# x times two of the four weights moved from row 0 to rows 1 and 2, and v2 made earlier

### What is the reference?

```python
out = x @ W[0]
T1 = adj @ x;              out = out + T1 @ W[1]
T2 = 2.0 * (adj @ T1) - x; out = out + T2 @ W[2]
T3 = 2.0 * (adj @ T2) - T1; out = out + T3 @ W[3]
x = layernorm(x + out + bias)
Ax = adj @ x
outer = 0.01 * sum(x * Ax, axis=1)
x = layernorm(x + 1.0 - 0.1 * x - outer)
```

### Which lines change?

In row 0 TensorE makes only the first two of the four x products of each row of blocks (one PSUM bank instead of two); the other two are made in the last two blocks of row 0 (two groups), of row 1 (seven) and of row 2 (seven). x is loaded as two pieces of 128 partitions and 1 MB instead of four pieces of 64 partitions and 0.5 MB, so it has two slots of the ring, held until the last product that reads them; the weights are loaded twice, once for either half of the partitions. `post_at` is `turn_at` instead of `turn_at + 2`, and the rounding of v2 and its rest go from VectorE to GpSimd, with two semaphores of their own.

```diff
@@ -135,7 +142,7 @@
-        rows.append(Row(DOWN, r, items, rows[-1] if rows else None, turn_at=turn_at, post_at=turn_at + 2,
+        rows.append(Row(DOWN, r, items, rows[-1] if rows else None, turn_at=turn_at, post_at=turn_at,
...
@@ -225,22 +232,33 @@
+        nonlocal clock
+            for n in p.x_at.get((row.r, k), []) if row.sweep == DOWN else []:
+                clock += X_US
+                b = p.x_halves[p.x_row(n) // (nb // 2)]
+                b.last_use = ("x", n + 1)
+                ends[id(b)] = clock
-    p.x_quarters = [Block(0, c, "x") for c in range(4)]
-    for c, b in enumerate(p.x_quarters):
-        last = max(p.x_order.index(r) for r in range(4 * c, 4 * c + 4))
-        b.last_use = ("x", last + 1)
-        ends[id(b)] = (last + 1) * (PLAIN_US + X_US)
+    p.x_halves = [Block(0, c, "x") for c in range(2)]
+    made = 0
+    for k in range(nb):
+        upto = p.x_order.index(min(k + 2, nb - 1)) + 1
+        p.x_at[0, k] = list(range(made, upto))
+        made = upto
+    p.x_at[0, nb - 2] += [nb]
+    p.x_at[0, nb - 1] += [nb + 1]
+    for r in (1, 2):
+        for i in range(7):
+            p.x_at[r, 2 * i + 2] = [nb + 7 * r - 5 + i]
-    for c, b in enumerate(p.x_quarters):
-        at = max(0, 4 * c - 2) + c
+    for at, b in zip((0, 5), p.x_halves):
...
@@ -479,6 +497,16 @@
+            def take_x(n):
+                r = p.x_row(n)
+                act.wait_ge(s_x_turned, n + 1)
+                if n < nb:
+                    act.activation(raw[:, r], x_bank(n)[:, :, 0:feat], ACT.Copy).then_inc(s_x_act, 1)
+                else:
+                    act.activation(operand[:, r, :, 0].rearrange("p t s f -> p t (s f)"), x_bank(n), ACT.Copy
+                                   ).then_inc(s_x_act, 1)
...
@@ -541,21 +566,26 @@
-            for r in range(nb):
-                n = p.x_order.index(r)
-                pool.wait_ge(s_x_act, 2 * n + 2)
-                pool.wait_ge(s_x_dve, 2 * n + 2)
-                if r >= 2:
-                    pool.wait_ge(s_taken, p.down[r - 2].again_turn + 1)
-                nc.gpsimd.tensor_tensor(stage[:, r % 2], operand[:, r, :, 0], operand[:, r, :, 1], ALU.add
-                                        ).then_inc(s_stage, 1)
-                if r == nb - 1:
-                    break
-                pool.wait_ge(s_stage, r + 1)
-                nc.gpsimd.tensor_copy(operand[:, r, :, 0, 0, :], raw[:, r]).then_inc(s_x_operand, 1)
-                pool.wait_ge(s_x_operand, 2 * r + 1)
-                nc.gpsimd.tensor_tensor(operand[:, r, :, 1, 0, :], raw[:, r], operand[:, r, :, 0, 0, :],
-                                        ALU.subtract).then_inc(s_x_operand, 1)
+            for r in range(nb + 1):
+                if r < nb:
+                    pool.wait_ge(s_x_act, nb + r + 1)
+                    pool.wait_ge(s_x_dve, nb + r + 1)
+                    if r >= 2:
+                        pool.wait_ge(s_taken, p.down[r - 2].again_turn + 1)
+                    nc.gpsimd.tensor_tensor(stage[:, r % 2], operand[:, r, :, 0], operand[:, r, :, 1], ALU.add
+                                            ).then_inc(s_stage, 1)
+                if r < nb - 1:
+                    pool.wait_ge(s_stage, r + 1)
+                    nc.gpsimd.tensor_copy(operand[:, r, :, 0, 0, :], raw[:, r]).then_inc(s_x_operand, 1)
+                    pool.wait_ge(s_x_operand, 2 * r + 1)
+                    nc.gpsimd.tensor_tensor(operand[:, r, :, 1, 0, :], raw[:, r], operand[:, r, :, 0, 0, :],
+                                            ALU.subtract).then_inc(s_x_operand, 1)
+                if r >= 1:
+                    pool.wait_ge(s_taken, p.down[r - 1].sums.turn + 1)
+                    nc.gpsimd.tensor_copy(operand[:, r - 1, :, 0, 1, :], v2_raw[:]).then_inc(s_v2_high, 1)
+                    pool.wait_ge(s_v2_high, r)
+                    nc.gpsimd.tensor_tensor(operand[:, r - 1, :, 1, 1, :], v2_raw[:], operand[:, r - 1, :, 0, 1, :],
+                                            ALU.subtract).then_inc(s_v2, 1)
...
@@ -577,7 +607,10 @@
-                    once(s_operand, "operand", operands_of(row.sweep, b.c))
+                    if row.sweep != DOWN3:
+                        once(s_v2, "v2", b.c + 1 if row.sweep == DOWN else nb)
+                    if row.sweep != DOWN:
+                        once(s_operand, "operand", operands_of(row.sweep, b.c))
...
@@ -694,31 +727,26 @@
-                r = p.x_order[n]
-                quarter = p.x_quarters[r // 4]
+                r, k = p.x_row(n), n // nb
+                block, part = p.x_halves[r // (nb // 2)], (low, high)[r // 4 % 2]
-                    pe.wait_ge(s_x_act, 2 * (n - 1))
-                    pe.wait_ge(s_x_dve, 2 * (n - 1))
-                once(s_ready, "ready", 2)
-                pe.wait_ge(s_slot[quarter.slot], quarter.landed)
-                for k, bank in enumerate(x_banks(n)):
-                    for t in range(tiles):
-                        at = r % 4 * wide + t * P
-                        last = nc.tensor.matmul(bank[:, t, :], a_ring[low, quarter.slot, at:at + P],
-                                                w_x[:, 2 * k:2 * k + 2].rearrange("f k g -> f (k g)"), start=t == 0,
-                                                stop=False, skip_group_check=True)
+                    pe.wait_ge(s_x_act, n - 1)
+                    pe.wait_ge(s_x_dve, n - 1)
+                once(s_ready, "ready", 3)
+                pe.wait_ge(s_slot[block.slot], block.landed)
+                for t in range(tiles):
+                    at = r % 4 * wide + t * P
+                    last = nc.tensor.matmul(x_bank(n)[:, t, :], a_ring[part, block.slot, at:at + P],
+                                            w_x[part, 2 * k:2 * k + 2].rearrange("f k g -> f (k g)"), start=t == 0,
+                                            stop=False, skip_group_check=True)
-                    if row.sweep == DOWN and row.r == 0 and k < nb:
-                        upto = p.x_order.index(min(k + 2, nb - 1)) + 1
-                        while n_x[0] < upto:
-                            multiply_x(n_x[0])
-                            n_x[0] += 1
+                    for n in p.x_at.get((row.r, k), []) if row.sweep == DOWN else []:
+                        multiply_x(n)
...
@@ -728,16 +756,14 @@
-            n_x = [0]
-                if row.r == 1:
-                    pe.wait_ge(s_x_act, 2 * nb)
-                    pe.wait_ge(s_x_dve, 2 * nb)
+            pe.wait_ge(s_x_act, 2 * nb)
+            pe.wait_ge(s_x_dve, 2 * nb)
...
@@ -825,14 +851,11 @@
+                        dve.wait_ge(s_v2, r)
-                    dve.drain()
-                    nc.vector.tensor_copy(operand[:, r, :, 0, 1, :], v2_raw[:])
-                    dve.drain()
-                    rest_of(r, 1, v2_raw[:]).then_inc(s_operand, 1)
...
@@ -901,6 +924,19 @@
+            def take_x(n):
+                r = p.x_row(n)
+                dve.wait_ge(s_x_act, n + 1)
+                if n < nb:
+                    nc.vector.tensor_tensor(total[:, r], x_bank(n)[:, :, feat:P],
+                                            bias_all[:].unsqueeze(1).broadcast_to([P, tiles, feat]), ALU.add
+                                            ).then_inc(s_x_dve, 1)
+                else:
+                    nc.vector.tensor_tensor(operand[:, r, :, 1].rearrange("p t s f -> p t (s f)"), x_bank(n),
+                                            operand[:, r, :, 0].rearrange("p t s f -> p t (s f)"), ALU.subtract
+                                            ).then_inc(s_x_dve, 1)
...
@@ -917,8 +953,10 @@
-            dve.wait_ge(s_weights, 16)
+                    for n in p.x_at.get((row.r, k), []) if row.sweep == DOWN else []:
+                        take_x(n)
+            dve.wait_ge(s_weights, 32)
```

More of the change, by code:

```diff
@@ L33 @@
 LONE_TURN, LONE_SIDE = 7, 6
-SPLIT_US, PLAIN_US, PAIR_US, X_US = 2.8, 1.8, 3.5, 1.8
+SPLIT_US, PLAIN_US, PAIR_US, X_US = 2.8, 1.8, 3.5, 0.9
 @dataclass
@@ L106 @@
     x_order: list = field(default_factory=list)
-    x_quarters: list = field(default_factory=list)
+    x_halves: list = field(default_factory=list)
+    x_at: dict = field(default_factory=dict)
     done_at: dict = field(default_factory=dict)
@@ L112, with x_row @@
     banks: list = field(default_factory=list)
+    def x_row(self, n):
+        return (self.x_order + sorted(self.x_order))[n]
 def half_of(r):
@@ L287, in plan, with chebyshev_program @@
     return p
-def chebyshev_program(nc: bass.Bass, a_blocks, x_cols, weights, bias, out):
+def chebyshev_program(nc: bass.Bass, a_blocks, x_halves, weights, bias, out):
     nb, _, _, _, wide = a_blocks.shape
@@ L293, in chebyshev_program @@
     half = tiles // 2
-    feat = x_cols.shape[0]
+    feat = out.shape[3]
     assert feat == 64 and wide == 512 and nb == 16
@@ L332, in chebyshev_program @@
         bias_all = sb("bias_all", [P, feat])
-        w_all = sb("w_all", [feat, 4, feat])
-        w_x = sb("w_x", [feat, 4, feat])
```

(25 more changed lines are left out.)

### What did one profiled run look like?

One profiled execution on the slowest core, in us unless ns is written; L12 is line 12 of the kernel. 1 busy time (PEld: TensorE's weight loads), 2 busy tenths in 40 slices (PEclk: granted clock), 3 DMA queues, 4 the chain that ended last, 5 costly groups with the idle time before them and its releaser, 6 DMA issues.

```text
span 1741.8 us, 18680 instructions
## 1 busy us (share of the span) xinstructions
PE 1647.9 (95%) x7396; PEld 1041.1 (60%) x7396; DVE 1069.3 (61%) x1185; ACT 824.5 (47%) x893; POOL 61.2 (4%) x71
## 2 busy tenths in 40 slices
PE   8988899999999999799999999999999999999885
PEld 5533345556666666578888885455566655666432
DVE  2211244456677777689898894477656766668255
ACT  2101233344566566577777774245444544466110
POOL 1000000001101100000000000000000000000000
PEclk9999999999999999899999999999999999999999
DMA  9899999999999987699999998899999999999996
GB/s 315 342 420 422 421 421 421 420 422 421 421 419 397 371 325 316 258 344 360 380 374 379 372 377 362 339 393 395 401 421 421 421 421 421 421 420 422 421 422 268
DMA packets 94871, 674.51 MB, mean 387 GB/s; under 512 B 10816, under 2 KB 12864, under 8 KB 12864
## 3 DMA queue, kind: packets, MB, share of 16 engines
q1 hardware_dynamic: 92192, 671.13, 95.1%
q10 hardware_dynamic: 2592, 2.20, 0.4%
HBM read 671.19 MB, written 2.10 MB: 387 GB/s over the span
## 4 chain that ended last, share of the span: by engine, by line
PE 80%; DMA 13%; DVE 4%; ACT 2%; DVEq 1%; issue 1%; SPq 0%; ACTq 0%
PE acc L585 18%; PE acc L589 18%; PE acc L587 18%; DMA a_ring<-a_blocks 13%; PE acc L597 9%; PE spare L610 6%; PE side L597 3%; PE side L610 2%; DVE a_low L786 2%; ACT a_high L443 1%; PE turned L610 1%; PE turned L661 1%; PE turned L707 1%; PE spare L707 1%; PE turned L691 1%
## 5 line engine op out<-in xcount | busy, mean ns | idle before, releaser
L786 DVE TENSOR_TENSOR a_low<-a_ring,a_high 128x1024 fp32r<-128x1024 f32 x708 | 852.8, 1237 | 326.6 <-ACT a_high L443 309.8
L443 ACT ACTIVATE a_high<-a_ring 128x1024 fp32r<-128x1024 f32 x708 | 734.6, 1057 | 452.3 <-DMA a_ring<-a_blocks 253.3
L585 PE MATMUL acc<-a_high,operand 128*128 128x512 f32 x1416 | 567.5, 401 | 35.0 <-DVE a_low L786 27.3
L589 PE MATMUL acc<-a_high,operand 128*128 128x512 f32 x1416 | 556.2, 393 | 0.0
L587 PE MATMUL acc<-a_low,operand 128*128 128x512 f32 x1416 | 555.8, 392 | 0.0
L585 PEld LDWEIGHTS acc<-a_high,operand 128*128 128x128 f32 x1416 | 268.2, 189 | 129.2 <-DVE a_low L786 51.2
L597 PE MATMUL side<-a_ring,raw 128*64 128x512 f32 x696 | 311.3, 601 | 0.0
L597 PE MATMUL acc<-a_ring,raw 128*64 128x512 f32 x640 | 298.9, 602 | 4.1 <-DMA a_ring<-a_blocks 4.0
L589 PEld LDWEIGHTS acc<-a_high,operand 128*128 128x128 f32 x1416 | 268.0, 189 | 58.1
L587 PEld LDWEIGHTS acc<-a_low,operand 128*128 128x128 f32 x1416 | 268.6, 190 | 52.8
L597 PEld LDWEIGHTS acc<-a_ring,raw 128*64 128x64 f32 x640 | 81.2, 137 | 150.5 <-issue 133.2
(11 more groups left out here) (82 smaller groups left out, 610.9 us busy)
## 6 DMA issues: line engine op xcount, KB each, us to landing
a_ring<-a_blocks SPq DMA_DIRECT2D x638, 1024.0 KB, 12.8
a_ring<-x_cols SPq DMA_DIRECT2D x4, 512.0 KB, 8.7
out<-total ACTq DMA_DIRECT2D x8, 256.0 KB, 9.4
w_all<-weights ACTq DMA_DIRECT2D x1, 64.0 KB, 5.8
bias_all<-bias ACTq DMA_DIRECT2D x1, 32.0 KB, 8.7
```

Of the source, the lines that this page charges most:

```text
L443: act.activation(a_high[:, n % HALVES, :], a_ring[:, b.slot, part], ACT.Copy).then_inc(s_high, 1)
L585: nc.tensor.matmul(acc[:, row.place, :], rounded, a_high[:, n % HALVES, part], start=first and t == 0, stop=False, skip_group_check=True)
L589: last = nc.tensor.matmul(acc[:, row.place, :], rest, a_high[:, n % HALVES, part], start=False, stop=False, skip_group_check=True)
L786: nc.vector.tensor_tensor(a_low[:, n % HALVES, :], a_ring[:, b.slot, part], a_high[:, n % HALVES, :], ALU.subtract).then_inc(s_low, 1)
```

### What were the times without the change?

| | |
|---|---|
| median of 3 runs | 1741.78 us (1741.56 to 1742.67) |
| the profiled execution | 1743.61 us, its span 1741.8 us |
| PE busy | 1647.9 us (95%) |
| DVE busy | 1069.3 us (61%) |
| ACT busy | 824.5 us (47%) |
| POOL busy | 61.2 us (4%) |
| blocks moved | 671.13 MB, 95.1% of the 16 DMA engines' span |
| chain that ended last | PE 80%, DMA 13%, DVE 4%, ACT 2% |

### Faster or slower?

New time over old: 0.9852, so faster.

The changed kernel takes 1715.61 us (median of 4 runs, 1714.67 to 1717.57) against 1741.74 us before (1741.56 to 1742.67): 26.1 us less, ratio 0.9852 with a 95% interval of 0.9839 to 0.9866. Measured once more, beside one of its parts, it took 1711.56 us against 1742.69 us, ratio 0.9826 (0.9808 to 0.9844).

A forecast was written before the change was run, and what follows sets the result against it. Transfers, held back by TensorE in row 0, were taken to bound the early rows, and TensorE the last ones. 1741.8 less 12 us for the queue and 9 us for early v2 gave 1720.8, predicted 1720 us, 1708 to 1732 at 8 in 10.

The forecast's parts named there:

- The transfers bound the early rows: Early rows of the first sweep: bound by transfers, as TensorE frees slots late in row 0; 12 us of queue.
- The sum of 12 us: Row 0, four stretches of 12 us: against 422 GB/s the queue lacks 5.1 MB, 12 us, expected back.
- The moved work fits into the idle time of rows 1 to 8: 14 us return in rows 1 and 2; a lead of up to seven blocks and idle time of rows 3 to 8 absorb them.
- The early v2 gives 9 us: Last rows, second product of the diagonal block: waits for v2 of 11.0 us in 5 times shorten, 9 us back.
- The two parts are separate: 12 us from the moved x products and 9 us from early v2 in the last rows, simply subtracted from 1741.8 us.
- GpSimd: Rounding of v2 and its rest: GpSimd's two operations are wanted only at the end of a row; no time put on them.
- The way to the other side: Pinned slots and x products in rows 1 and 2 starve the queue, VectorE splits late: about 1748 us; slower 0.04.

The follow-up runs named there:

- the move alone: The kernel after with post_at back at turn_at + 2 and the rounding of v2 and its rest back on VectorE: 1736.15 us, ratio 0.9957.

### Why was the prediction right, and where it was off?

Forecast were 1720 us, 1708 to 1732 us: 12 us from moving x products out of row 0 and 9 us from making v2 earlier. Measured were 1715.6 us, 26.1 us less than the 1741.7 us before.

**The main cause.** It is two causes of like size. First, TensorE's x products in row 0 held back the transfers: a slot of the ring is freed only when TensorE is done with its block, so the queue ran at 270 to 363 GB/s from 32 to 80 us, and the rows behind it were bound by the transfers and could not make it up. With half of each x product moved to rows 1 and 2 it ran at 369 to 422 GB/s in the same stretch. Putting the products back into row 0, with all else as changed, brought the kernel to 1724.67 us: 9.1 and 13.1 us more than the two measurements of the changed kernel (1715.61 and 1711.56 us), the second on another chip, and 10.6 us more than the changed kernel with v2's rest on VectorE (1714.10 us), on the same chip. Second, in the last rows of the down sweep TensorE waited for v2, 11.0 us in five times; with v2 made early alone the kernel took 1725.50 us against 1742.91 us before, 17.4 us less, of which the traces place 13.9 us in rows 10 to 15.

**The transfers bound the early rows: right.** The sum of 12 us came from the rates that the queue lacked against 422 GB/s. By the starts of v2 the changed kernel is 12.0 us ahead at row 0 and 12.6 us at row 10. The forecast took the queue to be nearly full all through row 0; it fell to 369 and 372 GB/s from 56 to 80 us, which the sum did not have. It also took half an x product to be half the time of a whole one, 14 us in all. A whole one took 2.05 us and half of one 1.16 us, so each group saved 0.89 us, 12.5 us in 14 groups, and a block of row 0 with its product took 2.95 us, not 2.85. The four stretches from 32 to 80 us brought 9.2 us of queue by their rates, and not 12; another 2.2 us came from 8 to 32 us, which the forecast did not count. That the sum of 12 us was met is in part luck.

**The moved work fits into the idle time of rows 1 to 8: right.** TensorE was the limit in the rows with seven x products (row 2 lasted 43.04 us against 40.0 us), the blocks piled up, and the next row took 34.35 us. By row 3 the changed kernel was 13.2 us ahead. The two slots that x now holds for long did not starve the queue: it ran at 398 and 422 GB/s in the two rows.

**The early v2 gives 9 us: right in kind, too small in size.** This is the term that was mis-sized. It was taken from the waits alone, two microseconds less than the 11.0 us that they add up to; one of the two was right, as 1.0 us is left. The waits went from 11.0 to 1.0 us, but in rows 10 to 15 the kernel became 13.9 us faster, with the x products moved or not. The step that was missing: the two waits of 3.4 us were followed by TensorE at the lower of its two clocks (granted 0.56 for 3.3 us, 1.06 us a matmul instead of 0.59 us), so the second product lasted 3.30 instead of 1.86 us in row 13, and 3.55 instead of 1.87 us in row 14. That is 3.1 us more; 10.0 and 3.1 us are 13.1 of the 13.9 us. The last 0.8 us are not traced to a cause. The kernel with v2 early alone was ahead by 4.3 us more outside these rows in its profile. Of that 1.8 us lie between rows 7 and 8 and 1.5 us behind the wait of row 15, both at the lower clock in the profile of the kernel before, and both also differ between two executions of the changed kernel (43.02 and 40.52 us from row 7 to row 8, at a granted clock of 0.97 and 1.00 from 340 to 400 us; 4.52 and 3.34 us in row 15). So that part is scatter, and the remaining microsecond is open.

**The two parts are separate: wrong, and it did not show in the sum.** The forecast let the early v2 act in the last rows only. The move of the x products alone, with v2 late as before, brought 6.8 us, not 12. VectorE works in order, and with v2 late it took an x product of rows 1 and 2 ahead of v2, after a pause of 5.5 us for that x product; TensorE waited 2.2 us for v2 in both rows, and the second products there took 2.29 and 2.58 us instead of 1.77 us, 5.8 us in all. With the move and v2 early in these two rows only, late in all others, the kernel took 1730.11 us, 12.6 us less than before. The early v2 thus also makes the move worth its 12 us.

**GpSimd: the forecast put nothing on it, and rightly.** With the rounding and the rest of v2 back on VectorE, at the early place, the kernel took 1714.10 us (1711.73 to 1714.99), with them on GpSimd 1715.61 and, on another chip, 1711.56 us.

**The way to the other side** (two pinned slots starve the queue, VectorE is held at the turn in every row, about 1748 us) did not come. The pause of VectorE at the turn is 1.89 us in the early rows and none in row 13, and v2 was ready 1.5 us ahead of its use there.

### What carries over to other kernels?

Where a stage bound by the matmuls stands ahead of one bound by the transfers, and both draw on one ring of buffers, take work that nothing needs yet out of the first and put it into the idle time of the second: the gain is what the queue lacked of its full rate, as far as the later idle time holds the moved work. When work is put between the steps of a row, look at each in-order engine for what now stands behind it: here an x product ahead of v2 took back about half of the gain of the move (6.8 against 12.6 us). Price a wait of TensorE of some microseconds with the matmuls at a lower clock that follow it, read off their durations, not with the wait alone; and look at more than one execution, as the same wait may be followed by either clock.

### What did the runs show of the hardware?

The same wait costs in two ways, and its length does not decide which. Behind 2.79 us of standing still in row 12 the second product's matmuls took 0.59 to 0.64 us in the kernel before, and up to 1.06 us in the two kernels that have the x products moved and v2 late in that row. The second pair of that product, in the kernel before and in the kernel with the x products moved and v2 late in all rows (the move alone, below):

```profile
569.96 0.59 PE L597 MATMUL acc<-a_ring,v_raw 128*64 128x512 f32 x1
...
565.63 1.06 PE L624 MATMUL acc<-a_ring,v_raw 128*64 128x512 f32 x1
```

Behind 3.36 and 3.35 us (rows 13 and 14 of the kernel before) they took up to 1.06 and 1.12 us. In row 15 TensorE waits 1.01 us in every profile, soon after another pause (0.89 us for the turn in the kernel before): the matmuls behind it took up to 1.06 us in the kernel before, in the move alone and in one execution of the kernel after, and 0.59 to 0.64 us in its other execution and in the other four kernels. And in the move alone the clock fell behind a wait of 2.23 us, in the third matmul pair of the product.

The first blocks of every profiled execution run at the lower clock too. In the kernel after the last matmul of 1.02 us starts at 15.3 us, in the profile of the move alone at 21.5 us, with the same work in front. The third block was done 3.5 us later there; 0.6 us of that is a later start of TensorE's first product (10.38 against 9.82 us), the rest the clock. The granted clock of the windows reads 1.00 in both stretches, so there the durations of the matmuls are the thing to read.
